# Inverse softmax sums on the head outputs, a shifted router schedule, and a regrouped tokenizer

### What is the reference?

```python
# B = 8 images and texts, 384 tokens of 192, 12 heads of 64, 8 experts, top 2
outs = [(patches_l[:, idx_l] grouped by 16) @ W_l.T + b_l for l in 0, 1, 2]      # 256, 64, 16 tokens of 64
outs = [outs[0], interp(outs[1], 256), interp(outs[2], 256)]
h = concat([concat(outs, -1) @ Wf.T + bf, txt], axis=1)
q, k, v = layernorm(h) @ w_qkv
h = h + (softmax(q @ k.T / 8) @ v) @ w_o
x = layernorm(h)
p, i = top_k(x @ Wr.T, 2)
h = h + sum_k softmax(p)_k * (gelu(x @ Wi[i_k].T + bi) @ Wo[i_k].T + bo)
```

### What was edited?

The probabilities stay unnormalised. A matmul of the inverse sums, broadcast over 64 columns, with the identity puts them along a row for each head; ScalarE copies that tile, and VectorE multiplies the head outputs by it in place of copying them. ScalarE now copies the first head's transposed probabilities and VectorE the second's. The third score block comes behind the second transposes. Router steps move one pair later, and GpSimd does only router work. The tokenizer multiplies the level weights by the fused weights first, stacks level 0 with the level-1 interpolation, and adds the biases through the level-2 term; the split of the attention weights comes behind the earlier tokenizer work, and the wait for the output weights moves to their first use.

```diff
@@ order of the work on TensorE, one step
                     if ahead:
                         project("q", s + 2)
-                    if scored:
-                        score(s + 1, 2)
                     transpose_probs(s, 0)
                     if ahead:
                         project("k", s + 2)
                     transpose_probs(s, 1)
+                    if scored:
+                        score(s + 1, 2)
                     if p == 0 and route:
                         project_out(b - 1)
-                    if p == 2 and route:
+                    if p == 3 and route:
                         route_transpose(b - 1)
-                    if p == 3 and route:
+                    if p == 4 and route:
                         route_logits(b - 1)
+                    if p == 5 and route:
+                        route_rank(b - 1)
...
                     transpose_probs(s, 2)
+                    spread_sums(s)
                     apply_probs(s)
-                    if p == 4 and route:
-                        route_rank(b - 1)
...
+            def spread_sums(s):
+                o = place("sums", s)
+                pe.wait_ge(r_ready, s + 1)
+                for m in range(MT):
+                    for e in range(2):
+                        last = pe.matmul(o[e * DH:(e + 1) * DH, m * P:(m + 1) * P], rinv[:, s % 2, e, m:m + 1].broadcast_to([P, DH]), ident[:],
+                                         start=True, stop=True)
+                done(last, "sums", s)
@@ GpSimd
-            def normalise(s):
-                pool.wait_ge(r_ready, s + 1)
-                for m in range(MT):
-                    last = pool.tensor_scalar(pr[s % 2][0][:, m, :], pr[s % 2][0][:, m, :], rinv[:, s % 2, 0, m:m + 1], None, ALU.mult)
-                last.then_inc(p_ready[0], 1)
...
+            for b in range(1, B):
+                if b > 1:
+                    for c in range(2):
+                        scatter_rows(b - 2, c)
+                route_rstd(b - 1)
+                route_slots(b - 1)
+            for c in range(2):
+                scatter_rows(B - 2, c)
             route_rstd(B - 1)
@@ ScalarE
+            def sums_spread(s):
+                full("sums", s)
+                j = ring.bank["sums", s]
+                if s > 1:
+                    act.wait_ge(x_free[ring.bank["heads", s - 2]], ring.nth["heads", s - 2])
+                act.activation(rrow[s % 2][:], bank[6 + j][:, 0:SEQ], ACT.Copy).then_inc(x_free[j], 1)
@@ VectorE
-                dve.tensor_copy(oT[:, s % NPAIR, :], bank[6 + j][:, 0:SEQ]).then_inc(x_free[j], 1)
+                dve.tensor_tensor(oT[:, s % NPAIR, :], bank[6 + j][:, 0:SEQ], rrow[s % 2][:], ALU.mult).then_inc(x_free[j], 1)
...
-                for m in range(MT):
-                    last = dve.tensor_scalar(pr[s % 2][1][:, m, :], pr[s % 2][1][:, m, :], rinv[:, s % 2, 1, m:m + 1], None, ALU.mult)
-                last.then_inc(p_ready[1], 1)
...
-                    if p == 1 and route:
+                    if p == 2 and route:
                         route_rows(b - 1)
+                    if p == 4 and route:
+                        route_choose(b - 1)
+                        route_masks(b - 1)
+                    if p == 5 and route:
+                        route_weights(b - 1)
...
-                    transposed(s, 2, 1)
-                    heads_copied(s)
+                    transposed(s, 2)
+                    if scored:
+                        invert_sums(s + 1)
+                    heads_scaled(s)
@@ tokenizer on TensorE
+            pe.matmul(bank[k % 4][EMB:STACK, 0:D], w0[:], wfa[0:EMB, :], start=True, stop=True).then_inc(t_pe, 1)
+            for kt in range(2):
+                last = pe.matmul(bank[k % 4][0:96, kt * D:(kt + 1) * D], w1[EMB:P, kt * 96:(kt + 1) * 96], wfa[EMB:P, :], start=True, stop=True)
+            for q in range(4):
+                for i in range(2):
+                    last = pe.matmul(bank[k % 4][0:96, i * D:(i + 1) * D], w2[:, kt * 96:(kt + 1) * 96], wfb[:], start=True, stop=True)
...
+            for b in range(0, B, 2):
+                for j in range(2):
+                    for kt in range(2):
+                        last = pe.matmul(bank[k % 4][0:64, j * D:(j + 1) * D], g1t[:, b + j, kt * 64:(kt + 1) * 64], m1[:, kt, :], ...)
+            for kt in range(8):
+                pe.matmul(o, g2t[:, kt, :], m2[:, kt, :], start=kt == 0, stop=False)
+            pe.matmul(o, bca[:].broadcast_to([P, P]), wfa[:], start=False, stop=False)
+            pe.matmul(o, bcb[:].broadcast_to([EMB, P]), wfb[:], start=False, stop=False)
+            pe.matmul(o, ones[0:1, :], bf_row[:], start=False, stop=True).then_inc(t_pe, 1)
             for a in range(2):
...
-                    pe.matmul(bank[k % 4][0:EMB, :], w0[:], g0t[:, b * P:(b + 4) * P],
-                              start=True, stop=True).then_inc(t_pe, 1)
...
-                    pe.matmul(bank[k % 4][:, 0:D], ya[:, c0:c0 + P], wfa[:], start=True, stop=False)
-                    pe.matmul(bank[k % 4][:, 0:D], yb[:, c0:c0 + P], wfb[:], start=False, stop=True).then_inc(t_pe, 1)
+                        pe.matmul(o, left[:, a, b + j, :], right[:, b + j, :], start=True, stop=False)
+                        last = pe.matmul(o, a2[:, b + j, a * P:(a + 1) * P], e2[:], start=False, stop=True)
...
-            pe.wait_ge(s_wot, 16)
```

More of the change, by code:

```diff
@@ L30 @@
 EMB = 64
+STACK = 64 + 48
+TOKW = 12
 E = 8
@@ L61, in products @@
             s = b * NPAIR + p
+            more, route = b + 1 < B, b > 0
             if s + 2 < NPAIRS:
@@ L64, in products @@
                 yield "k", s + 2
-            if p == 0 and b > 0:
+            if p == 0 and route:
                 for m in range(MT):
                     yield "projected", b - 1, m
-            if p == 2 and b > 0:
+            if p == 3 and route:
                 for kt in range(2):
                     yield "routed", b - 1, kt
-            if p == 3 and b > 0:
+            if p == 4 and route:
                 yield "logits", b - 1
-            if p == 3 and b + 1 < B:
+            if p == 5 and route:
+                yield "ranks", b - 1
+            if p == 3 and more:
                 for kt in range(2):
                     yield "tokens", b + 1, kt
-            if p >= 4 and b + 1 < B:
+            if p >= 4 and more:
                 for i in range(3 * p - 12, 3 * p - 9):
                     yield "values", b + 1, i // 2, i % 2
+            yield "sums", s
             yield "heads", s
-            if p == 4 and b > 0:
-                yield "ranks", b - 1
     for m in range(MT):
@@ L197, in fused_layer_kernel @@
         rinv = sb(at, "rinv", [P, 2, 2, MT])
+        rrow = [sb(at, f"rrow{i}", [P, SEQ]) for i in range(2)]
         wot = sb(at, "wot", [P, NPAIR, D])
@@ L303, in _ @@
                 sp.dma_start(dst_[:], src).then_inc(s_const, 16)
-            for dst_, src in ((w0, W0T), (w1, W1T), (w2, W2T), (a1, A1), (a2, A2)):
-                sp.dma_start(dst_[:], src).then_inc(s_tokw, 16)
+            for dst_, src in ((w0[:], W0), (w1[EMB:P, :], W1), (w2[:], W2), (a2[:], A2)):
+                sp.dma_start(dst_, src).then_inc(s_tokw, 16)
+            for a in range(2):
+                sp.dma_start(g0b[:, a, :, 0:64], A1T[:, a]).then_inc(s_tokw, 16)
             sp.dma_start(wfa[:], WfT[0:P, :]).then_inc(s_tokw, 16)
@@ L487, in _ @@
             pe.wait_ge(s_const, 48)
+            pe.wait_ge(s_setup, 2)
             k = 0
@@ L494, in start_product @@
                     pe.wait_ge(t_ev, max(first - 3, needs))
+            pe.wait_ge(s_tokw, 16 * TOKW)
+            start_product(k)
+            pe.matmul(bank[k % 4][EMB:STACK, 0:D], w0[:], wfa[0:EMB, :], start=True, stop=True).then_inc(t_pe, 1)
+            k += 1
+            start_product(k)
+            for kt in range(2):
+                last = pe.matmul(bank[k % 4][0:96, kt * D:(kt + 1) * D], w1[EMB:P, kt * 96:(kt + 1) * 96], wfa[EMB:P, :], start=True, stop=True)
+            last.then_inc(t_pe, 1)
+            k += 1
+            for q in range(4):
+                start_product(k)
+                for i in range(2):
+                    kt = 2 * q + i
+                    last = pe.matmul(bank[k % 4][0:96, i * D:(i + 1) * D], w2[:, kt * 96:(kt + 1) * 96], wfb[:], start=True, stop=True)
+                last.then_inc(t_pe, 1)
+                k += 1
             for level, src in ((1, g1b), (2, g2b)):
@@ L502, in _ @@
                     k += 1
[L503 to L515, removed]
             for b in range(0, B, 2):
-                start_product(k, 5)
+                start_product(k, 8)
                 for j in range(2):
-                    last = pe.matmul(bank[k % 4][EMB:P, j * TOK_IMG:(j + 1) * TOK_IMG],
-                                     e1[:, (b + j) * 64:(b + j + 1) * 64], a1[:], start=True, stop=True)
+                    for kt in range(2):
```

(175 more changed lines are left out.)

63 lines of the change are left out of this document (23 added, 40 removed).

### What did one profiled run look like?

One profiled execution on the slowest core, in us unless ns is written; L12 is line 12 of the kernel. 1 busy time (PEld: TensorE's weight loads), 2 busy tenths in 40 slices (PEclk: granted clock), 3 DMA queues, 4 the chain that ended last, 5 costly groups with the idle time before them and its releaser, 6 DMA issues.

```text
span 1144.6 us, 18681 instructions
## 1 busy us (share of the span) xinstructions
PE 925.1 (81%) x5672; PEld 750.2 (66%) x5673; DVE 580.1 (51%) x1520; ACT 448.2 (39%) x1222; POOL 387.8 (34%) x508
## 2 busy tenths in 40 slices
PE   0597889878888888788788788786189999999990
PEld 0434657656656656566566566564189999999990
DVE  0313565566566566466466466464634444444444
ACT  0420564454454454455455455354222222222220
POOL 6700233334434434424424424426412122211220
PEclk9955899989989989989999999998589999999995
DMA  7900000000000000000000000003411111111118
GB/s 181 217 4 21 1 1 1 1 1 5 18 1 5 18 1 8 14 1 8 15 1 10 12 1 11 11 1 132 160 35 38 38 41 41 38 39 41 41 38 251
DMA packets 30764, 43.02 MB, mean 38 GB/s; under 512 B 5779, under 2 KB 27380, under 8 KB 30324
## 3 DMA queue, kind: packets, MB, share of 16 engines
q1 hardware_dynamic: 21108, 28.48, 8.9%
q0 software_dynamic: 6400, 11.46, 3.1%
q10 hardware_dynamic: 3200, 2.36, 0.7%
HBM read 28.86 MB, written 14.62 MB: 38 GB/s over the span
## 4 chain that ended last, share of the span: by engine, by line
PE 53%; ACT 17%; DVE 14%; POOL 8%; DMA 4%; issue 4%; SPq 1%; ACTq 0%; DVEq 0%; POOLq 0%
ACT pr L885 12%; PE bank L753 11%; PE bank L788 10%; PE bank L645 8%; PE bank L618 4%; PE bank L575 4%; PE bank L655 4%; DVE pr L1173 4%; PE bank L779 3%; ACT pT L892 3%; PE bank L630 3%; POOL pr L397 2%; DVE nmax L1159 2%; DVE kT L1081 2%; DMA g<-in_xp,i 2%
## 5 line engine op out<-in xcount | busy, mean ns | idle before, releaser
L397 POOL TENSOR_SCALAR pr<-pr,rinv 128x384 f32<-128x384 f32 x144 | 193.3, 1354 | 423.8 <-DVE rinv L1170 423.8
L885 ACT ACTIVATE pr<-bank,nmax 128x384 f32<-128x384 f32 x288 | 165.8, 589 | 228.1 <-DVE nmax L1159 228.1
L645 PE MATMUL bank<-pT,v 128*64 128x384 f32 x576 | 125.0, 507 | 57.5 <-DVE pT L1178 51.4
L1159 DVE TENSOR_REDUCE nmax<-bank 128x1 f32<-128x384 f32 x288 | 142.4, 549 | 15.5 <-PE bank L618 15.5
L480 POOL DMA_INDIRECT routed_results<-yv,dst x56 | 53.8, 961 | 238.0 <-DVE yv L1305 224.8
L753 PE MATMUL bank<-wih,xT 96*128 x456 | 132.5, 352 | 0.4 <-issue 0.4
L630 PE MATMUL bank<-ident,pr 128*128 128x128 f32 x864 | 124.7, 281 | 9.8 <-ACT pT L892 9.8
L892 ACT ACTIVATE pT<-bank 128x384 f32<-128x384 f32 x240 | 110.4, 518 | 55.9 <-PE bank L630 55.6
L575 PE MATMUL bank<-xb,wq 96*128 96x384 f32 x576 | 127.1, 357 | 0.2 <-DVE qT L1078 0.2
L618 PE MATMUL bank<-kT,qT 64*128 64x384 f32 x864 | 109.6, 379 | 20.0 <-ACT pr L885 18.7
L618 PEld LDWEIGHTS bank<-kT,qT 64*128 64x128 f32 x864 | 76.8, 199 | 63.9 <-ACT pr L885 33.0
(11 more groups left out here) (150 smaller groups left out, 1226.7 us busy)
## 6 DMA issues: line engine op xcount, KB each, us to landing
xr<-routed_rows SPq DMA_DIRECT2D x58, 97.0 KB, 1.9
wi<-in_WiT SPq DMA_DIRECT2D x1, 4608.0 KB
wo<-in_WoT SPq DMA_DIRECT2D x1, 4608.0 KB, 15.4
z<-routed_results ACTq DMA_DIRECT2D x8, 288.0 KB, 9.1
z<-routed_results SPq DMA_DIRECT2D x8, 288.0 KB, 8.6
out<-h SPq DMA_DIRECT2D x8, 288.0 KB, 7.8
routed_rows<-in_spare_rows SPq DMA_DIRECT2D x1, 1164.0 KB, 34.0
a<-in_A SPq DMA_DIRECT2D x1, 1024.0 KB
```

What stands on the lines that cost most here:

```text
L397: last = pool.tensor_scalar(pr[s % 2][0][:, m, :], pr[s % 2][0][:, m, :], rinv[:, s % 2, 0, m:m + 1], None, ALU.mult)
L645: last = pe.matmul(o[e * DH:(e + 1) * DH, 0:SEQ], v[b % 2][:, j, n * DH:(n + 1) * DH], pT[e][:, j, :], start=j == 0, stop=j == MT - 1)
L885: act.activation(pr[s % 2][e][:, m, :], bank[2 * ((s * MT + m) % 2) + e][:, 0:SEQ], ACT.Exp, bias=nmax[:, s % 2, e, m:m + 1], accum_out=rs ...
L1159: dve.tensor_reduce(nmax[:, s % 2, e, m:m + 1], bank[2 * (unit % 2) + e][:, 0:SEQ], AX_X, ALU.max, negate=True).then_inc(s_max, 1)
```

### How long did it take before?

| | before |
|---|---|
| median of 3 runs | 1148.09 us (1147.6 to 1149.11) |
| profiled execution, its time | 1146.46 us |
| its span | 1144.6 us |
| mean granted TensorE clock | 0.916 |
| TensorE busy | 925.1 us, 81% |
| VectorE busy | 580.1 us, 51% |
| ScalarE busy | 448.2 us, 39% |
| GpSimd busy | 387.8 us, 34% |
| normalising on GpSimd (L397) | 193.3 us |
| normalising on VectorE (L1173) | 82.8 us |

### Faster or slower?

Run time went down by 4.4%.

| | before | after |
|---|---|---|
| median | 1147.84 us (1146.5 to 1149.11, 4 runs) | 1097.19 us (1096.61 to 1098.14, 4 runs) |
| ratio, 95% interval | | 0.956 (0.9543 to 0.9576) |
| span of the profiled execution | 1144.6 us | 1095.7 us |
| granted clock, mean | 0.916 | 0.932 |
| TensorE busy | 925.1 us (81%) | 941.3 us (86%) |

What follows compares the result with a forecast made beforehand. TensorE was taken to set the pace in attention, 82% busy from 370 to 490 us. The sum was 1148 - 60 + 24 - 4 + 2 = 1110 us, stated as 1112, range 1094 to 1136.

Steps and rivals of the forecast that it cites:

- both mechanisms in attention: Attention: removing TensorE's once-a-batch wait saves 60 us; spreading the inverse sums on TensorE costs 24 us net.
- the tokenizer's term: Tokenizer: about 9 us off, 2 us by a later output-weight wait, against regrouping about 7 us later; net -4 us.
- the wait: Attention, seven batches: TensorE's 6.96 us wait and 1.5 us of slow matmuls after it both go, 7 x 8.5 = 60 us.
- The spreading: Attention, TensorE: six more float32 matmuls a pair, 0.9 to 1.0 us, partly hidden; 0.5 us net, 48 pairs, 24 us.
- stay sixteen a half, 0.94 us apart: Tokenizer: the final products of each half keep their number and their spacing of 0.94 us.
- The later regrouping: Tokenizer: some 37 products before the gathers, with weight split and regroup queued behind, may start the 55 us regrouping 7 us later.
- The end of attention: End of attention: both scatters of batch six now stand before the last inverse deviations, costing +2 us.
- The expert stage: Expert stage: claimed to be unchanged.

### Why was the prediction nearly right?

The forecast was 1112 us within 1094 to 1136; 1097.19 us was measured, near the lower edge. Its direction and both mechanisms in attention held; the tokenizer's term was six times too small. That the time fell inside the range is in part luck: the tokenizer gave 20 us more than forecast and the wait 9 us less. With the wait as forecast and the tokenizer as measured the sum of 1110 us becomes about 1090, below the range.

**What moved the time.** Three parts, added one on the other, account for it: the new tokenizer alone took about 24 us off (1146.44 to 1122.55 us); with the router one pair later on top, 50.8 us more (1071.76 us); the spread sums in place of the normalisation then put about 25 us back (1097.19 us). The main cause is the removed wait: once in each of seven batches TensorE stood 7 us because VectorE waited for GpSimd's inverse deviations at the router's centring, 48.7 us over all batches. With the centring and the router steps behind it one pair later that wait of VectorE is zero, the longest wait of TensorE for the transposed tile fell from 6.9 to 1.8 us and the batch period from 85.2 to 78.6 us, while GpSimd kept its normalisation. With the sums spread and the router at its old pairs the wait was gone too, and the kernel took 1096.61 us. So the whole change pays twice for one wait, once with a free step and once with a dear one; the forecast credited the two steps together and did not ask whether one is enough.

**The wait, forecast at 60 us: right in kind, a sixth too large.** The forecast took 8.5 us in each of seven batches, 7 us of wait and 1.5 us for slow matmuls behind it. With the router moved on top of the new tokenizer, and nothing else, the six middle batches lost 6.6 us each: 5.5 us of idle time of TensorE, since smaller waits stay in its place, and 1.0 us of busy time, at a granted clock of 0.98 where it was 0.96. The last routed batch lost 9.1 us. In the whole change the clock still falls in two of the six middle batches (0.94, where the others have 0.98 to 1.00), after 2.16 us of waiting for the router's transposed copies, and those two batches are 84.3 and 84.4 us long where the other four are 79.9 to 81.5. The same wait stands in all six, so why two lose the clock is open.

**The spreading, forecast at 24 us net: right.** Left out alone, it gave 25.6 us. The estimate of 0.9 to 1.0 us for its slot was too large (0.70 us measured), and so was the part that I took to be hidden; the two errors cancel. Of 0.70 us only 0.17 were hidden.

**The tokenizer, forecast at -4 us: this is the step that failed.** 24.5 us went before attention. The prediction said that the final products "stay sixteen a half, 0.94 us apart", as if that were their price. It was the price of their neighbours. Before, a product on 128 rows alternated with one on 64, and the weight loader sat idle 0.44 us before 30 of the 32 products. The change stacks level 0 and level 1 on 112 rows, beside a product on 128. With one of the two cut to 64 rows the kernel took 1114.48 us, spaced at 0.94 us as before; with both at 64 rows the spacing was 0.64 us. The row of the load in the kernel before, idle until "issue" and not for a semaphore, already said that nothing outside TensorE was holding it. The Trainium skill, TensorEngine Tiling (Array Packing), section Key Properties, states that changing the tiling mode drains TensorE. If a product on 64 rows counts as another mode than one on 112 or 128, the 0.94 against 0.64 us of these runs agrees, and gives it a price of 0.30 us a product at 1.2 GHz; no run shows the drain itself. The new products were also followed by 2.4 GHz inside each half, which the prediction did not look for: 0.33 us a product from about 63 us on. Of the 24.5 us the gap is worth about 8 and the clock about 7. With both gone, one product cut to 64 rows, attention still began 9.6 us earlier than before, which is near the 11 us that the prediction took off before it added 7 us for a later regrouping.

**The later regrouping, forecast at 7 us later: wrong in sign.** The first row is the kernel before, the second the kernel after:

```profile
55.26 0.47 DVE L1014 COPY g0b<-g 128x384 f32<-128x384 f32 x1 [17.73 <-DMA g<-in_xp,i]
53.99 0.36 DVE L1034 COPY g0b<-g 128x384 f32<-128x384 f32 x1 [3.80 <-DMA g<-in_xp,i]
```

It began at 53.99 us, and at 55.26 before. In both kernels it starts when the gathered patches land, and the work put in front of it used up slack: VectorE's idle time there fell from 17.73 to 3.80 us and no further. I priced some 37 earlier products at up to 0.94 us. They ran from 20 to 41 us at a granted clock of 1.00 (sixteen of 192 columns in 6.28 us, 0.39 each), and the weight split was done by 47.4 us. The order mattered as well: before, the level-1 regroup stood behind the split of the attention weights until 34.43 us; after, it ran at 18.05 us.

**The end of attention, forecast at +2 us:** nothing; the last router pass took 45.2 us where it took 45.5. Both scatters of the batch before were through in time: they ran from 736.3 to 743.7 us, and GpSimd then still waited 0.55 us for VectorE. The expert stage took 1.3 us more in the profiled execution. From the last output projection to the end the profiled executions of all the kernels here, whose expert code is one, took 358.4 to 360.2 us, so that is a difference between executions.

### What carries over to other kernels?

A wait that can be removed by moving a step should be tried with the move alone first: here the move gave 50.8 us, and the restructuring beside it cost 25 us, because TensorE, the bottleneck, took over work of engines that had time to spare. When a load on TensorE is idle until "issue" and no semaphore is named, look at the shapes of its neighbours: stacking two short products into one of 112 rows beside one of 128, or keeping all neighbours of one height, can be worth more than the arithmetic saved. The idle loader alone is no sign, though. Before the matmuls that apply the probabilities, all on 128 rows, the profile after shows the same word:

```profile
436.29 0.14 PEld L652 LDWEIGHTS bank<-pT,v 128*64 128x64 f32 x2 [0.18 <-issue]
```

There the loader waits while 384 columns stream, and TensorE loses next to nothing: twelve records take 2.10 us, 0.175 each, and 384 columns at 2.4 GHz are 0.16. What counts is the spacing of the products against their columns. Do not carry the spacing of a row into a changed sequence unless the rows beside it stay the same.

### What did the runs show of the hardware?

- Alternating products of 64 and 128 contracted rows, 192 columns in float32 at 1.2 GHz, are 0.94 us apart; of 112 and 128, or of 64 and 64, 0.64 us. With 64 and 128 alternating, the loader is idle 0.44 us before each product. Other pairs of heights were not tried in turn.
- The granted clock rose from 0.50 to its upper level (0.96 from 73 to 77 us, products 0.33 us apart) within a stretch of products on 112 and 128 rows 0.64 us apart. It did so in both halves of the tokenizer in the whole change, and in both halves in each of the four other kernels with this tokenizer and the products uncut (0.69 to 0.76 over 57 to 77 us). With both products on 64 rows it stayed at 0.50 over the same 20 us, at the same spacing and nearly the same busy share, and in the second half as well; that is one execution. Whether the rows in use decide it, or something else in that one execution, is left open.
- The Trainium skill, TensorE: Matmul & The Clock Gate, section "What's actually happening", says that activity releases the throttle. The halves of the kernel after agree. The 15 us before in which matmul records are busy 14.94 us stayed at 0.50, so the busy time of these records did not tell here whether the clock would rise.
- A load of the same 64 rows did overlap the product in flight. With both products on 64 rows, of the two loads that begin at 59.29 us, 0.65 us together, the first lies inside the product that began at 58.97 and ends at 59.81.
